# Attention stage of a decoder layer: value products in two halves of 256 queries, five banks shared by score tiles and outputs

## The chip, the cores and the metric

One core of a Trainium2 chip runs the program. The metric is the device time in microseconds of one execution; the kernel before has a median of 1156.47 us in three timed runs (1155.84 to 1157.19).

The engines are TensorE (PE, and PEld for its weight loads), VectorE (DVE), ScalarE (ACT), GpSimd (POOL) and SyncE (SP, which here only issues DMAs). Each works through its own list of instructions in order, and they wait for one another by semaphores. PSUM, where matmuls write, has eight banks; one bank holds 128 rows of 512 fp32 numbers.

## The reference, cut to what matters

```python
# x (4, 1024, 256); 16 heads of 16; ctx (4, 64, 256)
q, k, v = split(layernorm(x) @ W_qkv + b_qkv)
energy  = einsum('bqhe,bkhe->bqhk', q, k)
attn    = softmax(energy, axis=-1) / sqrt(256)
out     = einsum('bihv,bvhd->bihd', attn, v).reshape(B, N, E)
x = x + out @ W_out + b_out                        # self-attention: the stage of this change
x = x + cross_attention(layernorm(x), ctx)
x = x + ffn(layernorm(x))                          # ternary weights, gelu, layernorm over 1024
```

The softmax needs the greatest score of every query. The kernel computes all scores twice: once with queries as rows, for the maxima alone, and once with keys as rows, for the exponentials.

## The kernel before

**Stages.** Until about 127 us (of the profiled execution) the first layernorm and the projection to q, k and v run, with a first share of the maxima. The attention stage follows, until about 815 us. Then come cross-attention and feed-forward in eight chunks of 512 rows. The change touches the attention stage only.

**Units.** There are 4 x 4 groups (batch, group of four heads g), in each two *half groups* of 512 queries (qc), in each 8 blocks of 128 keys (kb). A *unit* U is one key block of one half group: 256 units, 8 in a half group (KB = 8), 32 half groups (HALVES). In unit U:

- `values(U)` adds the products of four heads' probabilities with the values into the outputs of the half group. Four heads go side by side, each with 32 weight columns, into 32 of the 128 rows of bank 4. They are in fp32, and each matmul shows as two records.
- `scores(U + 1, k)`, k = 0 to 3, computes the scores of the next unit, keys by queries, one bank each of three (0, 1, 2). ScalarE turns each into probabilities (`exps`, line 770), in two buffers `prob` (even and odd units).
- `max_tile(t)`, four in each unit, computes scores as queries by keys for a later half group (LEAD = 56 tiles ahead). VectorE reduces each to its row maxima (`reduce_tile`, line 1075). The tiles use a ring of four banks (3, 5, 6, 7).

A score or tile matmul uses only 48 or 50 rows of the array, heads 0 and 2 in the lower strip of 64 rows and heads 1 and 3 in the upper one. Two neighbouring matmuls of opposite strips run at the same time (a *pair* in what follows). Scores come in the order of heads 1, 0, 3, 2 (`ST_HEADS`), tiles alternate 0, 1.

**The row of maxima.** After the last tile of a half group VectorE combines and splits its maxima in three small steps (`split_max`, behind three reductions, in units with U % 8 = 2). TensorE transposes them into one more bank of the tile ring (`max_transpose`, in units with U % 8 = 4, ahead of the unit's first tile, for half group U // 8 + 1), ScalarE copies the result to `mt` (`m_copy`, line 763), and SP writes it by four DMAs as extra rows under the queries (`m_rows`, line 417). `scores` of the first unit of a half group waits for these (`m_loaded`), so that the score matmul subtracts the maxima by itself.

**Outputs.** When a half group is over, ScalarE copies bank 4 to `ot` (line 837, between exp 2 and exp 3 of the next unit), and SP writes it to DRAM by five DMAs (`o_write`). SP's order is m_rows(h + 1), o_write(h), m_rows(h + 2), and so on.

**Waits that matter.** `values(U)` waits for all four exps of its unit. The score n (4U + k) waits until the exp of score n - 3 has read its bank. The first exp of unit U + 1 waits for `values(U - 1)`, whose buffer it overwrites. `max_tile` waits until its bank's last user has been read.

**TensorE's order** is written out by hand (the loop over U): tile 0, score 0, tile 1, score 1, tile 2, score 2, values(U), score 3, tile 3. From LAST_ROWS = 243 on there are no more tiles, and weights of later stages are prepared between the units; score 3 then comes ahead of values. ScalarE also does four `abs_part` in units 72 to 78 (line 781), a step of the weights' quantisation.

Of the kernel before, what the change touches and what calls it, by code (L numbers as in the profile page):

```python
# [96 lines left out]
EARLY_TILES = 2 * EARLY_PAIRS * (NCH - EARLY)  # L97
LEAD = EARLY_TILES
LAST_ROWS = GROUPS * UNITS - 13
TAIL_OUT = LAST_ROWS + 4  # L100
TAIL_T2 = GROUPS * UNITS - 3
TILES = GROUPS * MAXT
# [34 lines left out]
ST_BEFORE = {n: max(k for k in range(n - 4, n) if k >= 0 and ST_BANK[k] == ST_BANK[n])  # L137
             for n in range(3, EXPS) if n != ST_TAIL + 3}

MAX_BANKS = (3, 5, 6, 7)  # L140
MAX_RING = []
for t in range(EARLY_TILES, TILES):
    if t % HALF == 8:
        MAX_RING.append(("rows", t // HALF - 1))
    MAX_RING.append(("tile", t))
MAX_RING.append(("rows", HALVES - 1))
MAX_BANK = {use: MAX_BANKS[n % 4] for n, use in enumerate(MAX_RING)}
MAX_BANK["rows", 0] = 2
MAX_BEFORE = {use: MAX_RING[n - 4] for n, use in enumerate(MAX_RING) if n >= 4}


def build(nc, x, ctxT, wqkv, bqk, bv, wout, bout, wqT, bq2, wkT, bk2, wvT, bv2, woT, bo2,
# [10 lines left out]
    with ctx:  # L163
# [573 lines left out]
        def _(act):  # L737
# [22 lines left out]
            def m_copy(f):  # L760
                act.wait_ge(m_transposed, f + 1)
                act.wait_ge(m_loaded, 16 * HG * f)
                act.activation(mt[:].bitcast(F32R), ps[0:PARTS * 16, MAX_BANK["rows", f], 0:P], ACT.Copy).then_inc(m_copied, 1)

            def exps(U, lo, hi):

                for n in range(4 * U + lo, 4 * U + hi):
                    j = ST_HEADS[n % 4]
                    act.wait_ge(st_done, n + 1)
                    act.activation(prob[:, U % 2, j // 2, j % 2, :], ps[:, ST_BANK[n], :], ACT.Exp).then_inc(exp_done, 1)  # L770

            def abs_part(i):

                w, h = (w_fc, w_p)[i // 2], i % 2
                if i == 0:
                    act.wait_ge(f_weights, F_LOADS)
                    for m in range(4):
                        act.wait_ge(parts_written[m], 16 * NCH)
                else:
                    act.wait_ge(abs_summed, i)  # L780
                act.activation(kbd[:].rearrange("p b n -> p (b n)")[:, 0:F], w[:].rearrange("p k n -> p (k n)")[:, h * F:(h + 1) * F], ACT.Abs,
                               accum_out=abs_sum[:, h, i // 2:i // 2 + 1]).then_inc(abs_summed, 1)
# [29 lines left out]

            exps(0, 0, 4)
            for U in range(GROUPS * UNITS):
                if U % KB == 4 and U // KB + 1 < HALVES - 1:
                    m_copy(U // KB + 1)
                if U == LAST_ROWS:
                    m_copy(HALVES - 1)
                if U % 2 == 0 and 72 <= U < 80:
                    abs_part(U // 2 - 36)  # L820
                if U in (90, 94):
                    raw, w = ((w_k2, w_q2), (w_v2, w_o2))[U // 4 - 22]
                    act.wait_ge(raw_loaded, 16 * 2)
                    act.activation(w[:, 0].bitcast(F32R), raw[:], ACT.Copy).then_inc(w_high, 1)
                if U + 1 < GROUPS * UNITS:
                    act.wait_ge(pv_done, U)
                    exps(U + 1, 0, 3)
                if U == TAIL_T2:
                    t2_copy(0, 0)
                    t2_copy(0, 1)  # L830
                if U == GROUPS * UNITS - 1:
                    act.wait_ge(prep_done, PREP_STEPS - 2)
                    q2_copy(0, 0)
                if U % KB == KB - 1:
                    act.wait_ge(pv_done, U + 1)
                    act.wait_ge(o_written, O_WRITES * (U // KB))
                    act.activation(ot[:], ps[:, 4, :], ACT.Copy).then_inc(o_copied, 1)
                if U + 1 < GROUPS * UNITS:
                    exps(U + 1, 3, 4)

# [180 lines left out]
        def _(dve):  # L1021
# [50 lines left out]
            def reduce_tile(t):  # L1072
                dve.wait_ge(max_mm_done, t + 1)
                group, qc, j, blk, half = max_place(t)
                dve.tensor_reduce(maxes[:, qc, j * BLK + blk, half:half + 1], ps[:, MAX_BANK["tile", t], :], AX.X,  # L1075
                                  ALU.max).then_inc(max_reduced, 1)
                if t % HALF < 3:
                    split_max(t // HALF - 1, t % HALF)
# [372 lines left out]
        def _(pe):  # L1451
# [36 lines left out]
            def score_tile(bank, t):  # L1488

                group, qc, j, blk, half = max_place(t)  # L1490
                g, q0 = group % NG, qc * CH + blk * P
                pe.matmul(ps[:, bank, :], stack(Qs[g], j, STACK, slice(q0, q0 + P)),  # L1492
                          stack(Ks[g], j, STACK, slice(half * 512, (half + 1) * 512)),
                          start=True, stop=True).then_inc(max_mm_done, 1)
# [72 lines left out]

            def max_bank(kind, n):  # L1570

                if (kind, n) in MAX_BEFORE:
                    kind0, n0 = MAX_BEFORE[kind, n]
                    pe.wait_ge(max_reduced if kind0 == "tile" else m_copied, n0 + 1)
                return MAX_BANK[kind, n]

            def max_tile(t):

                if t >= TILES:
                    return  # L1580
                if t % HALF == 8:
                    max_transpose(t // HALF - 1)
                if t % MAXT == 0:
                    b, g = divmod(t // MAXT, NG)
                    pe.wait_ge(group_loaded[g], GROUP_LOADS * (b + (g > 0)))
                score_tile(max_bank("tile", t), t)

            def max_transpose(f):

                r = max_bank("rows", f)  # L1590
                pe.wait_ge(m_split, f + 1)
                pe.transpose(ps[:, r, 0:P], msp[:], ident[:]).then_inc(m_transposed, 1)

            def scores(U, k):

                group, s = divmod(U, UNITS)
                if group == NG * B:
                    return
                g, (qc, kb) = group % NG, divmod(s, KB)
                n, j = 4 * U + k, ST_HEADS[k]  # L1600
                if kb == 0 and k == 0:
                    pe.wait_ge(m_loaded, 16 * HG * (U // KB + 1))
                if n in ST_BEFORE:
                    pe.wait_ge(exp_done, ST_BEFORE[n] + 1)
                elif n >= ST_TAIL:
                    pe.wait_ge(max_reduced, TILES)
                    pe.wait_ge(m_copied, HALVES)
                pe.matmul(ps[:, ST_BANK[n], :], stack(Ks[g], j, ROWS, slice(kb * P, (kb + 1) * P)),  # L1608
                          stack(Qs[g], j, ROWS, slice(qc * CH, (qc + 1) * CH)), start=True, stop=True).then_inc(st_done, 1)

            def values(U):

                group, s = divmod(U, UNITS)
                b, g = divmod(group, NG)
                kb = s % KB
                pe.wait_ge(exp_done, 4 * U + 4)
                if kb == 0 and U:
                    pe.wait_ge(o_copied, U // KB)
                for j in range(HG):
                    v = ((b * KB + kb) * H + g * HG + j) * VCOL  # L1620
                    i = pe.matmul(ps[32 * j:32 * j + 32, 4, :], V_all[:, v:v + 32],  # L1621
                                  prob[:, U % 2, j // 2, j % 2, :], start=(kb == 0), stop=(kb == KB - 1))
                i.then_inc(pv_done, 1)

            freed = {"t2": (t2_low_done, 2), "q2": (q2_copied, 2), "s": (less_done, 8), "pt": (pt_copied, 8), "val": (o2_low_done, 2),
                     "o2": (x2_added, 2), "out": (x1_added, 2), "t3": (t3_low, 2)}
# [61 lines left out]
            scores(0, 3)  # L1688
            for U in range(GROUPS * UNITS):
                t = LEAD + 4 * U  # L1690
                if U == LAST_ROWS:
                    max_transpose(HALVES - 1)
                max_tile(t)
                scores(U + 1, 0)
                max_tile(t + 1)
                scores(U + 1, 1)
                if U == 0:
                    pe.wait_ge(max_reduced, EARLY_TILES)
                max_tile(t + 2)
                scores(U + 1, 2)  # L1700
                if U == 0:
                    pe.wait_ge(parts_ready, 4 * NCH)
                if U > LAST_ROWS:
                    scores(U + 1, 3)
                if U == GROUPS * UNITS - 1:
                    q2(0, 0)
                values(U)
                if LAST_ROWS < U <= LAST_ROWS + 3:
                    prepare(U - LAST_ROWS - 1)
                if TAIL_OUT <= U < TAIL_OUT + 2:  # L1710
                    out_proj(0, U - TAIL_OUT)
                if U == TAIL_T2:
                    t2(0, 0)
                    t2(0, 1)
                if U <= LAST_ROWS:
                    scores(U + 1, 3)
                max_tile(t + 3)


            pe.wait_ge(exp_done, EXPS)  # L1720
            def x_scores(c, t):
# [236 lines left out]
```

## Time and profile before

| | us |
|---|---|
| median of three runs | 1156.47 |
| profiled execution | 1160.71 |
| its span, first to last instruction | 1158.9 |
| mean granted TensorE clock in it | 0.992 |
| PE busy | 1122.6 |
| DVE busy | 989.9 |
| ACT busy | 873.8 |
| POOL busy | 339.5 |

The span has 19,267 instructions. Matmuls are pipelined and the ends of their records are modelled, so a record's start says more than its length: the time that a matmul costs is the distance to the next start. The engines' busy time is the union of their records. In a timeline, a piece with "x4" is four neighbouring instructions of one kind, and the text in brackets gives the idle time before the piece and what ended it.

### The profile page before, as it was taken

What the parts mean: (1) busy time and instruction counts of PE and PEld (TensorE: products, weight loads), DVE (VectorE), ACT (ScalarE), POOL (GpSimd) and SP (SyncE); (2) the same over time, 40 slices, a digit from 0 to 9 for tenths busy, and PEclk for the clock granted to TensorE, in tenths of its full rate; (3) what the DMA queues carried; (4) which work ended last, traced back from release to release, by engine and by line L of the source; (5) the groups of instructions that cost most, each with busy time, mean ns of one, the idle gap of its engine ahead of it and who ended that gap; (6) DMA issues with size and microseconds to landing.
All of it is one profiled execution on the core that took longest, in us unless ns stands there. A gap on an engine that the chain in (4) does not pass through costs nothing. (4 is left out here: it accounts for less than half of the span.)

```text
span 1158.9 us, 19267 instructions
## 1 busy us (share of the span) xinstructions
PE 1122.6 (97%) x6760; PEld 597.8 (52%) x6760; DVE 989.9 (85%) x1863; ACT 873.8 (75%) x1620; POOL 339.5 (29%) x511
## 2 busy tenths in 40 slices
PE   8989999999999999999999999999889999999987
PEld 6544333333333333333333333334668788788776
DVE  5678899999999998999999999977797789778843
ACT  4312588888898887888888888877568989899875
POOL 2124001210210220220220200002458676767535
PEclk9999999999999998999999999999999999999999
DMA  5888204453312321422331400012211201200001
GB/s 181 255 222 245 76 7 65 82 138 45 61 34 38 61 47 25 79 42 30 63 51 21 72 6 7 11 50 78 62 55 56 76 19 56 74 20 20 1 20 37
DMA packets 45936, 75.00 MB, mean 65 GB/s; under 512 B 10128, under 2 KB 23824, under 8 KB 45840
## 3 DMA queue, kind: packets, MB, share of 16 engines
q0 software_dynamic: 9648, 27.27, 13.7%
q1 hardware_dynamic: 36192, 46.50, 13.6%
q8 instruction: 54, 0.88, 0.3%
q14 instruction: 42, 0.34, 0.1%
HBM read 47.53 MB, written 25.69 MB: 63 GB/s over the span
## 5 line engine op out<-in xcount | busy, mean ns | idle before, releaser
L1075 DVE TENSOR_REDUCE maxes<-ps 128x1 f32<-128x512 f32 x968 | 607.2, 684 | 33.3 <-PE ps L1492 17.4
L770 ACT ACTIVATE prob<-ps 128x512 f32<-128x512 f32 x1024 | 532.1, 603 | 121.6 <-PE ps L1608 120.1
L1608 PE MATMUL ps<-Qs,Ks 50*128 50x512 f32 x1024 | 378.7, 453 | 4.3 <-ACT prob L770 2.0
L1608 PEld LDWEIGHTS ps<-Qs,Ks 50*128 50x128 f32 x1024 | 169.0, 186 | 310.5 <-ACT prob L770 298.6
L1492 PE MATMUL ps<-Ks,Qs 48*128 48x512 f32 x1024 | 324.4, 434 | 4.0 <-DVE maxes L1068 2.6
L1621 PE MATMUL ps<-prob,V_all 128*32 128x512 f32 x2048 | 274.9, 609 | 0.0
L1492 PEld LDWEIGHTS ps<-Ks,Qs 48*128 48x128 f32 x1024 | 167.7, 187 | 51.8 <-DVE maxes L1068 15.9
L396 POOL DMA_DIRECT2D Qs<-qk_scratch x90 | 44.6, 503 | 467.6 <-PE ps L1621 467.4
L641 POOL TENSOR_TENSOR pe_<-pe_,rsum 128x512 f32<-128x512 f32 x64 | 66.8, 1046 | 62.7 <-DVE rsum L1306 62.7
L757 ACT ACTIVATE parts<-ps,b_qk 128x512 fp32r<-128x512 f32 x32 | 22.0, 688 | 68.6 <-PE ps L1453 68.6
L1621 PEld LDWEIGHTS ps<-prob,V_all 128*32 128x32 f32 x2048 | 40.4, 108 | 63.7 <-ACT prob L770 42.8
L1269 DVE TENSOR_REDUCE nmx<-ps 128x8 f32<-128x512 f32 x64 | 43.1, 674 | 30.2 <-PE ps L1731 29.6
L1453 PE MATMUL ps<-t_fc,xn3T 128*128 128x512 f32 x256 | 66.3, 401 | 0.2 <-DVE xn3T L1337 0.2
L1821 PE MATMUL ps<-t_p,fT 128*128 128x256 f32 x448 | 64.4, 288 | 0.9 <-DVE fT L1345 0.9
L1453 PE MATMUL ps<-xnT_a,w_qkv 128*128 128x512 f32 x128 | 61.2, 611 | 0.0
L595 POOL TENSOR_TENSOR x_b<-x_in,b_out 128x1024 f32<-128x1024 f32 x8 | 19.1, 2391 | 129.0 <-DMA x_in<-in_x 129.0
L1821 PEld LDWEIGHTS ps<-t_p,fT 128*128 128x128 f32 x448 | 55.8, 188 | 1.6 <-DVE fT L1345 1.4
L1453 PEld LDWEIGHTS ps<-t_fc,xn3T 128*128 128x128 f32 x256 | 45.8, 188 | 14.7 <-issue 5.9
L1297 DVE TENSOR_REDUCE psum<-pe_ 128x8 f32<-128x512 f32 x64 | 42.5, 663 | 9.3 <-ACT pe_ L853 8.6
L853 ACT ACTIVATE pe_<-pe_ 128x512 f32<-128x512 f32 x64 | 39.6, 628 | 11.3 <-DVE pe_ L1279 11.1
L862 ACT ACTIVATE pT<-ps 128x512 f32<-128x512 f32 x64 | 36.9, 596 | 14.5 <-PE ps L1743 13.8
L1345 DVE SCALAR_TENSOR_TENSOR fT<-ps,ln_w,fT 128x512 fp32r<-128x512 f32 x56 | 40.7, 739 | 8.0 <-ACT fT L941 7.9
(165 smaller groups left out, 1351.1 us busy)
## 6 DMA issues: line engine op xcount, KB each, us to landing
qk_scratch<-parts SPq DMA_DIRECT2D x32, 512.0 KB, 5.4
Qs<-qk_scratch POOLq DMA_DIRECT2D x90, 128.0 KB, 5.1
Ks<-qk_scratch POOLq DMA_DIRECT2D x90, 128.0 KB, 7.4
o_scratch<-ot SPq DMA_DIRECT2D x128, 32.0 KB
x_in<-in_x SPq DMA_DIRECT2D x8, 512.0 KB, 6.7
on_raw<-o_scratch SPq DMA_DIRECT2D x8, 512.0 KB
r_raw<-r_scratch SPq DMA_DIRECT2D x16, 256.0 KB
xa<-in_x POOLq DMA_DIRECT2D x7, 512.0 KB, 4.9
```

Source lines behind the costliest of these rows:

```text
L396: queue.dma_start(dst[lo:lo + D, :, :], heads[r]).then_inc(loaded[g], 16)
L641: pool.tensor_tensor(p, p, rsum[:, i, :, None].broadcast_to([P, 8, CTX]), ALU.mult).then_inc(p_ready, 1)
L770: act.activation(prob[:, U % 2, j // 2, j % 2, :], ps[:, ST_BANK[n], :], ACT.Exp).then_inc(exp_done, 1)
L1075: dve.tensor_reduce(maxes[:, qc, j * BLK + blk, half:half + 1], ps[:, MAX_BANK["tile", t], :], AX.X, ALU.max).then_inc(max_reduced, 1)
L1269: dve.tensor_reduce(nmx[:, i, :], ps[:, BANK["s", c, i], :].rearrange("p (h t) -> p h t", h=8), AX.X, ALU.max, negate=True).then_inc(nmx_d ...
L1297: dve.tensor_reduce(psum[:, i, :], pe_[:, i, :].rearrange("p (h t) -> p h t", h=8), AX.X, ALU.add).then_inc(psum_done, 1)
L1345: dve.scalar_tensor_tensor(out=f_part(place, 1).bitcast(F32R), in0=ps[:, r, :], scalar=ln_w[:, t:t + 1], in1=f_part(place, 0), op0=ALU.mul ...
L1453: return pe.matmul(o, lhsT, rhs, start=(k == 0), stop=(k == n - 1), **kw)
L1492: pe.matmul(ps[:, bank, :], stack(Qs[g], j, STACK, slice(q0, q0 + P)), stack(Ks[g], j, STACK, slice(half * 512, (half + 1) * 512)), start= ...
L1608: pe.matmul(ps[:, ST_BANK[n], :], stack(Ks[g], j, ROWS, slice(kb * P, (kb + 1) * P)), stack(Qs[g], j, ROWS, slice(qc * CH, (qc + 1) * CH)) ...
L1621: i = pe.matmul(ps[32 * j:32 * j + 32, 4, :], V_all[:, v:v + 32], prob[:, U % 2, j // 2, j % 2, :], start=(kb == 0), stop=(kb == KB - 1))
L1821: i = pe.matmul(ps[:, 6 + blk // 2, (blk % 2) * E:(blk % 2 + 1) * E], f_part(ft_bank(c, t)[1], part)[:, blk * P:(blk + 1) * P].bitcast(F32 ...
```

## The change

Only the attention stage changes.

1. `values` takes a range of query columns. In units 0 to 243 it is called twice, for queries 0 to 255 and 256 to 511, with tiles and scores before, between and behind; the tail keeps the whole product.
2. TensorE's order becomes: values low, tile 0, tile 1, tile 2, score 2, score 3 of unit U + 1, score 0 of unit U + 2, values high, tile 3, score 1 of unit U + 2. In units with U % 8 = 0 or 5 tile 2 comes behind values high.
3. The outputs no longer keep bank 4. Banks 3 to 7 are five; each half group's outputs hold one, and the other four form the ring of tiles and maxima. When a new half group takes the next bank of the ring, the old one's bank joins the ring, behind its copy.
4. The transpose of the maxima comes at the end of units with U % 8 = 4.
5. ScalarE does exps 0 and 1 of the next unit first, then abs_part, weight copy, `m_copy` (units with U % 8 = 5 in place of 4) and the copy of outputs (U % 8 = 0, for the half group that is over), then exp 2 and exp 3. The abs_parts stand in units 74, 76, 78 and 79.

```diff
+ABS_UNITS = (74, 76, 78, 79)
-MAX_BANKS = (3, 5, 6, 7)
...
+def ring_uses(U):
+    uses = [("out", U // KB)] if U % KB == 0 and U else []
+    uses += [("tile", t) for t in range(LEAD + 4 * U, min(LEAD + 4 * U + 4, TILES))]
+    if U % KB == 4:
+        uses.append(("rows", U // KB + 1))
+    return uses
+RING = [3, 5, 6, 7]
+RING_BANK = {("out", 0): 4}
+for U in range(LAST_ROWS):
+    for use in ring_uses(U):
+        r = RING.pop(0)
+        RING_BANK[use] = r
+        if r in ring_last:
+            RING_BEFORE[use] = ring_last[r]
+        ring_last[r] = use
+        if use[0] == "out":
+            kept = RING_BANK["out", use[1] - 1]
+            RING.append(kept)
+            ring_last[kept] = ("out", use[1] - 1)
+        else:
+            RING.append(r)
...
 # ScalarE
+            def out_copy(h):
+                act.wait_ge(pv_done, KB * (h + 1))
+                if h:
+                    act.wait_ge(o_written, O_WRITES * h)
+                act.activation(ot[:], ps[:, RING_BANK["out", h], :], ACT.Copy).then_inc(o_copied, 1)
             for U in range(GROUPS * UNITS):
-                if U % KB == 4 and U // KB + 1 < HALVES - 1:
-                    m_copy(U // KB + 1)
                 if U == LAST_ROWS:
                     m_copy(HALVES - 1)
-                if U % 2 == 0 and 72 <= U < 80:
-                    abs_part(U // 2 - 36)
+                if U + 1 < GROUPS * UNITS:
+                    act.wait_ge(pv_done, U)
+                    exps(U + 1, 0, 2)
+                if U in ABS_UNITS:
+                    abs_part(ABS_UNITS.index(U))
...
+                if U % KB == 5 and U < LAST_ROWS:
+                    m_copy(U // KB + 1)
+                if U % KB == 0 and 0 < U < LAST_ROWS:
+                    out_copy(U // KB - 1)
                 if U + 1 < GROUPS * UNITS:
-                    act.wait_ge(pv_done, U)
-                    exps(U + 1, 0, 3)
+                    exps(U + 1, 2, 3)
...
-                if U % KB == KB - 1:
-                    act.wait_ge(pv_done, U + 1)
-                    act.wait_ge(o_written, O_WRITES * (U // KB))
-                    act.activation(ot[:], ps[:, 4, :], ACT.Copy).then_inc(o_copied, 1)
+                if U % KB == KB - 1 and U > LAST_ROWS:
+                    out_copy(U // KB)
                 if U + 1 < GROUPS * UNITS:
                     exps(U + 1, 3, 4)
 # TensorE
-            def values(U):
+            def values(U, lo, hi):
...
                 pe.wait_ge(exp_done, 4 * U + 4)
-                if kb == 0 and U:
-                    pe.wait_ge(o_copied, U // KB)
+                r = RING_BANK["out", U // KB]
+                if kb == 0 and lo == 0:
+                    ring_bank("out", U // KB)
                 for j in range(HG):
                     v = ((b * KB + kb) * H + g * HG + j) * VCOL
-                    i = pe.matmul(ps[32 * j:32 * j + 32, 4, :], V_all[:, v:v + 32],
-                                  prob[:, U % 2, j // 2, j % 2, :], start=(kb == 0), stop=(kb == KB - 1))
-                i.then_inc(pv_done, 1)
+                    i = pe.matmul(ps[32 * j:32 * j + 32, r, lo:hi], V_all[:, v:v + 32], prob[:, U % 2, j // 2, j % 2, lo:hi],
+                                  start=(kb == 0 and lo == 0), stop=(kb == KB - 1 and hi == CH), skip_group_check=True)
+                if hi == CH:
+                    i.then_inc(pv_done, 1)
...
             for U in range(GROUPS * UNITS):
                 t = LEAD + 4 * U
+                if U == 0:
+                    (tiles 0 to 2 and scores 0 and 1 of unit 1)
                 if U == LAST_ROWS:
                     max_transpose(HALVES - 1)
-                max_tile(t)
-                scores(U + 1, 0)
-                max_tile(t + 1)
-                scores(U + 1, 1)
...
-                values(U)
+                    pe.wait_ge(o_copied, HALVES - 2)
+                if U <= LAST_ROWS:
+                    late = U and U % KB in (0, 5)
+                    values(U, 0, CH // 2)
+                    if U:
+                        max_tile(t)
+                        max_tile(t + 1)
+                        if not late:
+                            max_tile(t + 2)
+                    scores(U + 1, 2)
+                    scores(U + 1, 3)
+                    scores(U + 2, 0)
+                    values(U, CH // 2, CH)
+                    if late:
+                        max_tile(t + 2)
+                    max_tile(t + 3)
+                    scores(U + 2, 1)
+                    if U % KB == 4 and U < LAST_ROWS - KB + 2:
+                        max_transpose(U // KB + 1)
...
-                if U <= LAST_ROWS:
-                    scores(U + 1, 3)
-                max_tile(t + 3)
```

`scores` itself is unchanged: its first call in a half group still waits for `m_loaded`.

## Rows read from the trace of the kernel before

**Rows 1.** The page, busy time of each engine and its share of the span
```profile
PE 1122.6 (97%) x6760; PEld 597.8 (52%) x6760; DVE 989.9 (85%) x1863; ACT 873.8 (75%) x1620; POOL 339.5 (29%) x511
```

**Rows 2.** Busy us and counts by engine, granted clock, DMA share, in 100 us
```profile
400.00:500.00 100.00, 98.57 (x592) 38.01 (x588) 93.44 (x159) 79.12 (x157) 14.38 (x26) 0.97 0.26 46
```

**Rows 3.** Timeline of PE: start, us, what, merged pieces; one unit of attention
```profile
521.13 1.07 PE L1621 MATMUL ps<-prob,V_all 128*32 128x512 f32 x8
522.13 0.50 PE L1608 MATMUL ps<-Qs,Ks 50*128 50x512 f32 x1
...
522.47 0.62 PE L1608 MATMUL ps<-Qs,Ks 50*128 50x512 f32 x2
522.70 0.63 PE L1492 MATMUL ps<-Ks,Qs 48*128 48x512 f32 x2
523.31 0.50 PE L1608 MATMUL ps<-Qs,Ks 50*128 50x512 f32 x1
523.74 1.06 PE L1621 MATMUL ps<-prob,V_all 128*32 128x512 f32 x8
```

**Rows 4.** Timeline of ACT, two units on from there
```profile
522.66 2.07 ACT L770 ACTIVATE prob<-ps 128x512 f32<-128x512 f32 x4 [0.54 <-PE ps L1608]
525.27 0.60 ACT L770 ACTIVATE prob<-ps 128x512 f32<-128x512 f32 x1 [0.54 <-PE ps L1608]
525.77 0.25 ACT L763 ACTIVATE mt<-ps 32x128 fp32r<-32x128 f32 x1
```

**Rows 5.** Timeline of DVE, reductions with a step of split_max
```profile
543.13 0.68 DVE L1075 TENSOR_REDUCE maxes<-ps 128x1 f32<-128x512 f32 x1
543.73 0.17 DVE L1094 SCALAR_TENSOR_TENSOR msp<-mrow,msp 128x16 fp32r<-128x16 f32 x1
543.81 1.28 DVE L1075 TENSOR_REDUCE maxes<-ps 128x1 f32<-128x512 f32 x2
```

**Rows 6.** Timeline of SP's queue: m_rows of two half groups
```profile
526.04 2.57 SPq L417 DMA_DIRECT2D Qs<-mt  x4
...
547.12 2.57 SPq L417 DMA_DIRECT2D Qs<-mt  x4
```

**Rows 7.** Groups by line: abs_part; then PE's timeline, values around one
```profile
L781 ACT ACTIVATE kbd<-w_fc 128x1024 f32<-128x1024 f32 x2 | 2.1, 1054 | 0.0
L781 ACT ACTIVATION_READ_ACCUMULATOR kbd<-w_fc 128x1 f32 x2 | 0.4, 198 | 0.0
...
321.15 1.06 PE L1621 MATMUL ps<-prob,V_all 128*32 128x512 f32 x8
...
324.14 1.06 PE L1621 MATMUL ps<-prob,V_all 128*32 128x512 f32 x8
```

**Rows 8.** Line L1453's forms: count, ns least/median/greatest, first and last start
```profile
L1453 PE MATMUL ps<-w_qkv,xnT_a x128: 379/379/634, 11.8 to 117.7; 128*128 128x256 f32 x128
...
L1453 PE MATMUL ps<-xnT_a,w_qkv x128: 592/592/1220, 13.6 to 126.5; 128*128 128x512 f32 x128
```

**Rows 9.** Timeline in the tail: four score matmuls without wait, then values
```profile
782.91 0.73 PE L1608 MATMUL ps<-Qs,Ks 50*128 50x512 f32 x4
...
783.57 0.16 PEld L1621 LDWEIGHTS ps<-prob,V_all 128*32 128x32 f32 x8 [0.36 <-issue]
```

**Rows 10.** Timeline of PE: transpose of the maxima among the pairs
```profile
525.17 0.33 PE L1592 MATMUL ps<-ident,msp 128*128 128x128 f32 x1
525.43 0.50 PE L1492 MATMUL ps<-Ks,Qs 48*128 48x512 f32 x1
```

**Rows 11.** m_rows: issues of line L417; then the last window with its packets
```profile
L417 SPq DMA_DIRECT2D Qs<-mt x4: 597/610/623, 526.0 to 528.0; - x4
...
529.30:529.40 0.10, 0.10 (x4) 0.00 (x0) 0.10 (x2) 0.10 (x1) 0.00 (x0) 1.00 0.09 26
```

**Rows 12.** Timeline of SP's queue: a write, and the issue that waited for it
```profile
816.34 0.56 SPq L473 DMA_DIRECT2D s_scratch<-ot  x1
818.08 0.34 SPq L515 DMA_DIRECT2D s_c<-s_scratch  x1
```

More of the change, by code:

```diff
@@ L138 @@
              for n in range(3, EXPS) if n != ST_TAIL + 3}
-MAX_BANKS = (3, 5, 6, 7)
[L141 to L149, printed above, removed]
+def ring_uses(U):
[6 more added lines that the diff above has]
+RING_BANK = {("out", 0): 4}
+RING_BEFORE = {}
+ring_last = {}
+for U in range(LAST_ROWS):
[11 more added lines that the diff above has]
+            RING.append(r)
+RING_BANK["rows", HALVES - 1] = RING[0]
+RING_BEFORE["rows", HALVES - 1] = ring_last[RING[0]]
+RING_BANK["out", HALVES - 1] = RING_BANK["out", HALVES - 2]
+RING_BEFORE["out", HALVES - 1] = ("out", HALVES - 2)
+RING_BANK["rows", 0] = 2
 def build(nc, x, ctxT, wqkv, bqk, bv, wout, bout, wqT, bq2, wkT, bk2, wvT, bv2, woT, bo2,
@@ L762, in m_copy @@
                 act.wait_ge(m_loaded, 16 * HG * f)
-                act.activation(mt[:].bitcast(F32R), ps[0:PARTS * 16, MAX_BANK["rows", f], 0:P], ACT.Copy).then_inc(m_copied, 1)
+                act.activation(mt[:].bitcast(F32R), ps[0:PARTS * 16, RING_BANK["rows", f], 0:P], ACT.Copy).then_inc(m_copied, 1)
             def exps(U, lo, hi):
@@ L1074, in reduce_tile @@
                 group, qc, j, blk, half = max_place(t)
-                dve.tensor_reduce(maxes[:, qc, j * BLK + blk, half:half + 1], ps[:, MAX_BANK["tile", t], :], AX.X,
+                dve.tensor_reduce(maxes[:, qc, j * BLK + blk, half:half + 1], ps[:, RING_BANK["tile", t], :], AX.X,
                                   ALU.max).then_inc(max_reduced, 1)
@@ L1566, in prepare, with ring_bank @@
                 i.then_inc(prep_mm, 1)
[L1570 to L1575, printed above, removed]
+            def ring_bank(kind, n):
+                if (kind, n) in RING_BEFORE:
+                    kind0, n0 = RING_BEFORE[kind, n]
+                    pe.wait_ge({"tile": max_reduced, "rows": m_copied, "out": o_copied}[kind0], n0 + 1)
+                return RING_BANK[kind, n]
             def max_tile(t):
@@ L1580, in max_tile @@
                     return
-                if t % HALF == 8:
-                    max_transpose(t // HALF - 1)
                 if t % MAXT == 0:
@@ L1585, in max_tile @@
                     pe.wait_ge(group_loaded[g], GROUP_LOADS * (b + (g > 0)))
-                score_tile(max_bank("tile", t), t)
+                score_tile(ring_bank("tile", t), t)
             def max_transpose(f):
-                r = max_bank("rows", f)
+                r = ring_bank("rows", f)
                 pe.wait_ge(m_split, f + 1)
@@ L1690, in _ @@
                 t = LEAD + 4 * U
+                if U == 0:
+                    max_tile(t)
+                    scores(1, 0)
+                    max_tile(t + 1)
+                    scores(1, 1)
+                    pe.wait_ge(max_reduced, EARLY_TILES)
+                    max_tile(t + 2)
+                    pe.wait_ge(parts_ready, 4 * NCH)
                 if U == LAST_ROWS:
                     max_transpose(HALVES - 1)
-                max_tile(t)
-                scores(U + 1, 0)
-                max_tile(t + 1)
-                scores(U + 1, 1)
[L1697 to L1703, printed above, removed]
-                    scores(U + 1, 3)
-                if U == GROUPS * UNITS - 1:
-                    q2(0, 0)
-                values(U)
+                    pe.wait_ge(o_copied, HALVES - 2)
[3 more added lines that the diff above has]
+                    if U:
+                        max_tile(t)
+                        max_tile(t + 1)
+                        if not late:
+                            max_tile(t + 2)
+                    scores(U + 1, 2)
+                    scores(U + 1, 3)
+                    scores(U + 2, 0)
+                    values(U, CH // 2, CH)
+                    if late:
+                        max_tile(t + 2)
+                    max_tile(t + 3)
+                    scores(U + 2, 1)
+                    if U % KB == 4 and U < LAST_ROWS - KB + 2:
+                        max_transpose(U // KB + 1)
+                else:
+                    for k in range(2 if U == LAST_ROWS + 1 else 0, 4):
+                        scores(U + 1, k)
+                    if U == GROUPS * UNITS - 1:
+                        q2(0, 0)
+                    values(U, 0, CH)
                 if LAST_ROWS < U <= LAST_ROWS + 3:
```

## Prediction

> **What bounds the kernel now.** I read the page's busy times first: PE 97%, DVE 85%, ACT 75% of the span [rows 1]. A busy PE is no proof of a bound, so next came the stretches: in 100 us in the middle of the attention stage PE is busy for 98.6, DVE for 93.4 and ACT for 79.1 [rows 2]. Then the timeline of one unit, engine by engine. TensorE starts values(U) at 521.13, takes 1.00 us until the first score matmul at 522.13, issues pairs of matmuls of opposite strips at 522.13, 522.47 and 522.70, then holds the last score matmul until 523.31 and starts the next values at 523.74 [rows 3]. That is 2.61 us a unit. ScalarE's fourth exp of that unit starts at 522.66, and 0.65 later TensorE goes on; ScalarE does four exps at a pitch of (2.07 - 0.60)/3 = 0.49 and then waits about half a microsecond [rows 4]. So the period is a ring of four links, not an engine: exp 3 to the held score matmul 0.65, that to values 0.43, values 1.00, score matmul to exp 3 0.53; sum 2.61. VectorE alone would need less: two reductions back to back take 1.28, a pitch of 0.60, so 2.40 for four, and the three steps of split_max add 0.08 each (reduction at 543.13, split at 543.73, next at 543.81) [rows 5].
>
> A half group is 8 units. Its m_rows DMAs start at 526.04 and 547.12, so its period is 21.08 us [rows 6]: 8 x 2.61 = 20.88, and 0.20 for the transpose and the copy of outputs. Units with an abs_part take 2.99 (321.15 to 324.14) [rows 7].
>
> **The change, part by part.** Time zero is the start of a unit's first half of values.
>
> *Half products.* A 512-column fp32 record lasts 592 ns and a 256-column one 379 [rows 8], 0.213 apart. A value product makes two records for each head (eight in a unit) and the four heads run side by side, so 256 columns fewer save 0.427, and half a product takes 1.00 - 0.427 = 0.573. Ends: 0.50 (exact half) and 0.68 (0.11 more, if a weight load shows once more). I take 0.573; two halves cost 1.15 where one whole cost 1.00.
>
> *Changing between pairs and values.* The first pair after values takes 0.34, a further pair 0.23 [rows 3]. In the tail four score matmuls without a wait, two pairs, stand between 782.91 and 783.57 [rows 9]: 0.66 = 0.34 + 0.32, so the last pair before values takes 0.32. A lone pair between two such changes takes 0.43: one follows values at 523.74 + 1.00 = 524.74, and the transpose behind it starts at 525.17 [rows 3, 10].
>
> > Rows 3 and 9 show that a pair costs 0.09 more where values follow. The Trainium skill (TensorEngine Tiling, Key Properties) says that changing the tiling mode drains the engine. It speaks against this change, which doubles those changes; were a change free, the unit would be that of rival C.
>
> The new ordinary unit on TensorE: values low 0.573; tiles 0 and 1 0.34; tile 2 with score 2 0.23; score 3 with the next unit's score 0 0.32; values high 0.573; tile 3 with score 1 0.43. Sum 2.47. Strips alternate along this order, so all of these are pairs.
>
> *The ring of waits.* Exp 3 to values 0.65; values low 0.573; first pair 0.34; score 2 to exp 2 0.43 (0.53 less the 0.11 by which a first pair after values is slower than a later one); exp 2 to exp 3 0.49. Sum 2.48. The old ring is cut from 2.61 to 2.48, and TensorE itself is late next, 0.01 behind; VectorE (2.40, or 2.43 with its splits) has 0.05 to spare, ScalarE (1.96) plenty. The ring of banks costs nothing in these units: a tile of the next unit asks for the bank of the same tile of this one, 2.48 later, and its reduction is over about 1.1 to 2.0 after its matmul.
>
> *Unit 4 of a half group* has the transpose between score 1 and the next values: 0.26 (525.17 to 525.43) [rows 10], so 2.47 + 0.26 = 2.73. *Units 0 and 5* put tile 2 behind values high, because "out" or "rows" takes a bank: 0.573 + 0.34 + 0.23 + 0.32 + 0.573 + 0.34 + 0.32 = 2.70. ScalarE's copies start at 0.82, after exp 1, and end by 1.31; exp 2 cannot start before 0.573 + 0.34 + 0.43 = 1.34, so they are hidden. Their cover is that gap; without it a unit would gain up to 0.49.
>
> *The row of maxima.* This is the step that is moved against its own consumer. The transpose now ends unit 4, and m_copy comes in unit 5 behind both first exps. Counted from unit 4: exp 3 at 1.83, exps 0 and 1 at 2.32 and 2.81, m_copy at 3.31, 0.25 long [rows 4]; that is 0.83 after the start of unit 5 (2.73). Behind it SP issues four DMAs of 0.61, from 526.04 to 528.0 [rows 6, 11]. Their last packets run until 529.4 [rows 11]. When a wait lets go after that is not shown for them; for the 8 KB s_scratch write, issued at 816.34 with SP waiting for it, the next issue came at 818.08, 1.74 later [rows 12]. So the row has landed 0.03 + 1.96 + 1.74 = 3.73 after m_copy: unit 5 + 4.56. Ends: 3.40 (no delay after the last packet) to 4.4. Score 0 of the next half group waits for it. It was issued in unit 7, about 7 us after the copy; now it stands in the middle of unit 6, at 2.70 + 0.573 + 0.34 + 0.23 = 3.84 of unit 5. It waits 0.72, and then is a lone matmul that had no weights loaded ahead: 0.43 to values instead of 0.32. Together 0.83, all on TensorE's path; queued behind it are values high, tile 3, score 1 and the whole next unit, and VectorE runs empty. Unit 6 takes 3.30. Nothing gives that back, since TensorE has no slack afterwards. 30 half groups meet it; the last row (m_rows 31) keeps its distance in the tail.
>
> *Sum.* Units 1, 2, 3, 7: 4 x 2.48 = 9.93; unit 4 2.73; units 0 and 5 5.40; unit 6 3.30: 21.36, against 21.08: +0.28 a half group, x30 = +8.4 us. The abs parts: 1.05 of activation and 0.20 of accumulator reading [rows 7] start at 0.82 and end at 2.07, 0.73 after exp 2 could start. It shows in full in units 74 and 79, 0.5 of it in 76 (beside the transpose), not in 78 (beside the wait): 1.9 against 4 x 0.38 = 1.5 before, +0.4. First unit and tail keep their work: 0, at most 1 us either way. Total +8.8.
>
> The profiled execution took 1160.7 us with a span of 1158.9, so it would become 1169.5. It is 4.2 above the median of the runs, 1156.47: its clock averages 0.97 in 400 to 500 us [rows 2], a stretch at 1.2 GHz that the timed runs need not have. To the median the sum adds the same: 1165.3.
>
> **The rivals.**
> A, faster: the row is in place when it is asked for. For it: only 0.72 us of 3.73 are missing, and the delay after the last packet is taken from a write to another memory. Against it: the packets alone end 0.4 after the score wants the row. Then a half group is 21.36 - 0.83 = 20.53, 0.55 less than now: 16.5 us, less 0.4: 1140. It decides from a landing 3.0 after m_copy. If the wait is only half as long, 1152 to 1157 comes out, where the verdict is no change.
> B, slower by more: halves nearer the upper end. At 0.62 each, 16 of them add 0.75 a half group, 23 us: 1188. For it: no row shows 32-column products of 256 columns, and eight more weight loads come to each unit. Against it: eight such loads take 0.16 now. A landing at 4.4 adds 0.67 x 30 = 20 us as well. More stretches at 1.2 GHz would add up to 4.2 us each, the distance of this profiled execution, which has one in this stage, from the median.
> C, VectorE becomes the bound: halves at 0.50 and changes that cost nothing, 4 x 0.23 + 1.00 = 1.92 on TensorE. Then 32 x 0.60 + 0.24 = 19.4, some 19.7 with a gap or two: 1.4 less, 42 us: 1114. The row's wait, which then would be longer, and rows 9 speak against it.
>
> **How the numbers follow.** Forecast (slower by 3 to 17 us) 0.48; B 0.17; A 0.21; C 0.04; the forecast's terms cancelling to within 0.2% (2.3 us, about what a measurement of this kernel can tell from no change) 0.10. That gives faster 0.25, same 0.10, slower 0.65. The likeliest case alone holds 1159 to 1174. The range takes in A's end and most of B: 1140 to 1186.
>
> **What would show it.** In the trace after: values halves 0.57 apart from what follows; ordinary units at 2.46 to 2.50; units 0 and 5 at 2.70; the first score matmul of each half group held until a DMA lands, 0.6 to 0.9 us, 30 times, with VectorE idle behind it; VectorE's busy share of the stage no higher than now. I am wrong if that wait is missing (A), if halves take over 0.62 (B), or if units come at 2.43 with VectorE never idle (C).

## The result and the profile after

The changed kernel takes 1174.25 us (median of four runs, 1168.88 to 1180.07), the kernel before 1156.83 beside it: ratio 1.0149, 95% interval 1.0092 to 1.0206. It is 17.4 us slower; 8.8 were forecast. The time lies inside the range (1140 to 1186), and just outside the 1159 to 1174 of the likeliest case alone. Ratios here leave out runs that spent long stretches at 1.2 GHz; where that matters it is said.

The page after, its busy times and three groups of instructions:

```profile
PE 1132.0 (96%) x8712; PEld 616.4 (52%) x8712; DVE 990.2 (84%) x1863; ACT 870.7 (74%) x1620; POOL 338.7 (29%) x511
...
L1110 DVE TENSOR_REDUCE maxes<-ps 128x1 f32<-128x512 f32 x968 | 607.8, 682 | 50.6 <-PE ps L1527 48.9
...
L1655 PE MATMUL ps<-prob,V_all 128*32 128x256 f32 (+1 forms) x4000 | 329.0, 401 | 0.0
L1641 PE MATMUL ps<-Qs,Ks 50*128 50x512 f32 x1024 | 299.4, 423 | 12.2 <-DMA Qs<-mt 11.0
```

VectorE and ScalarE are busy as long as before [rows 1]; the loss is idle time. VectorE's reductions now have 50.6 us of idle time before them, 48.9 of it ended by a tile of TensorE (33.3 and 17.4 before), and a releaser appears that was not there: the DMAs of the row of maxima. The waits of 200 to 700 us (in the columns: us in all, times, longest) show it for both TensorE rows:

```profile
PEld ps L1641 <- DMA Qs<-mt: 18.9, 23, 0.9
...
PE ps L1641 <- DMA Qs<-mt: 9.0, 23, 0.5
```

It comes 23 times, once in each half group of that stretch. TensorE's timeline from unit 1 to unit 7 of one half group and into the next, values low at 529.65, 532.15, 534.67, 537.18, 539.90, 542.61:

```profile
529.65 0.64 PE L1655 MATMUL ps<-prob,V_all 128*32 128x256 f32 x8
530.22 0.73 PE L1527 MATMUL ps<-Ks,Qs 48*128 48x512 f32 x3
530.56 0.62 PE L1641 MATMUL ps<-Qs,Ks 50*128 50x512 f32 x3
531.11 0.64 PE L1655 MATMUL ps<-prob,V_all 128*32 128x256 f32 x8
531.68 0.49 PE L1527 MATMUL ps<-Ks,Qs 48*128 48x512 f32 x1
531.68 0.49 PE L1641 MATMUL ps<-Qs,Ks 50*128 50x512 f32 x1
532.15 0.64 PE L1655 MATMUL ps<-prob,V_all 128*32 128x256 f32 x8
...
539.64 0.33 PE L1625 MATMUL ps<-ident,msp 128*128 128x128 f32 x1
539.90 0.64 PE L1655 MATMUL ps<-prob,V_all 128*32 128x256 f32 x8
...
542.61 0.64 PE L1655 MATMUL ps<-prob,V_all 128*32 128x256 f32 x8
543.17 0.73 PE L1527 MATMUL ps<-Ks,Qs 48*128 48x512 f32 x3
543.52 0.62 PE L1641 MATMUL ps<-Qs,Ks 50*128 50x512 f32 x2
544.52 0.49 PE L1641 MATMUL ps<-Qs,Ks 50*128 50x512 f32 x1 [0.38 <-DMA Qs<-mt]
```

The first seven lines are unit 1 in the form that the prediction laid out: 0.57, pairs, 0.57, a lone pair of 0.47, 2.50 in all against 2.61 in [rows 3]. In unit 6 the third pair misses its second half: score 0 of the next half group could have started with score 3 at 543.75 and starts at 544.52. ScalarE and SP in the same place:

```profile
540.47 0.26 ACT L789 ACTIVATE mt<-ps 32x128 fp32r<-32x128 f32 x1
```

```profile
540.76 2.57 SPq L443 DMA_DIRECT2D Qs<-mt  x4
```

m_copy ends 0.83 after unit 5 begins at 539.90, as forecast; the score goes on 544.52 - 540.76 = 3.76 after the first issue (3.70 forecast). Unit by unit of a half group, us (medians over the half groups of the profiled execution; before, a unit is one pass of the loop and ends where its own values start):

| unit (mod 8) | before | forecast | after |
|---|---|---|---|
| 1, 2, 3, 7 | 2.61 | 2.48 | 2.51 |
| 4 (transpose) | 2.74 | 2.73 | 2.72 |
| 0, 5 (tile 2 deferred) | 2.70, 2.61 | 2.70 | 2.69, 2.70 |
| 6 (row's wait) | 2.61 | 3.30 | 3.33 |
| half group | 21.08 | 21.36 | 21.49 |

So 30 x 0.41 = 12.3 us come from the half groups. Most of the rest goes with the clock. The four runs lie in the order of their mean granted clocks: 1168.88 at 0.997, 1171.12 at 0.995, 1177.38 at 0.989, 1180.07 at 0.988. The kernel before was timed 56 more times beside the experiments; its four runs at 0.997 took 1155.9 to 1159.5, median 1156.2. At that clock the change therefore costs about 12.7, with a single run of the changed kernel to go by. The other 4.7 go with a lower mean clock, 0.992 against 0.995 in the middle of those 56. With four runs it is not shown that the change itself lowers the clock. In the profiled execution one stretch shows it, 130 to 150 us, just behind the start of the stage, after and before:

```profile
130.00:150.00 20.00, 20.00 (x115) 6.74 (x107) 11.23 (x21) 10.71 (x20) 0.00 (x0) 0.50 0.07 27
```

```profile
130.00:150.00 20.00, 20.00 (x119) 7.79 (x122) 17.61 (x32) 15.18 (x31) 0.00 (x0) 0.91 0.08 28
```

The third number from the end is the clock. At 0.50 VectorE gets 21 instructions done, 18 of them reductions; at 0.91 it gets 32 done, 29 of them reductions.

### The profile page after: what moved, and what is told of

The parts are those of the page before. It is cut to its first block and busy times, and to the rows that moved or that the text cites. A ratio compares the mean times of both kernels' runs of the same rounds, so it can differ in the third digit from the quotient of the medians.

```text
span 1175.5 us, 23171 instructions
## 1 busy us (share of the span) xinstructions
PE 1132.0 (96%) x8712; PEld 616.4 (52%) x8712; DVE 990.2 (84%) x1863; ACT 870.7 (74%) x1620; POOL 338.7 (29%) x511
## 5 line engine op out<-in xcount | busy, mean ns | idle before, releaser
L1110 DVE TENSOR_REDUCE maxes<-ps 128x1 f32<-128x512 f32 x968 | 607.8, 682 | 50.6 <-PE ps L1527 48.9
L1655 PE MATMUL ps<-prob,V_all 128*32 128x256 f32 (+1 forms) x4000 | 329.0, 401 | 0.0
L1641 PE MATMUL ps<-Qs,Ks 50*128 50x512 f32 x1024 | 299.4, 423 | 12.2 <-DMA Qs<-mt 11.0
L1527 PE MATMUL ps<-Ks,Qs 48*128 48x512 f32 x1024 | 302.5, 483 | 3.3 <-DVE maxes L1103 2.6
L1527 PEld LDWEIGHTS ps<-Ks,Qs 48*128 48x128 f32 x1024 | 117.0, 185 | 223.3 <-DVE maxes L1110 151.3
L1641 PEld LDWEIGHTS ps<-Qs,Ks 50*128 50x128 f32 x1024 | 154.2, 187 | 49.0 <-DMA Qs<-mt 23.8
L1655 PEld LDWEIGHTS ps<-prob,V_all 128*32 128x32 f32 x4000 | 79.1, 108 | 151.7 <-issue 89.4
```

Of the source, the lines that this page charges most:

```text
L1655: i = pe.matmul(ps[32 * j:32 * j + 32, r, lo:hi], V_all[:, v:v + 32], prob[:, U % 2, j // 2, j % 2, lo:hi], start=(kb == 0 and lo == 0), s ...
```

## The experiments

**The row of maxima one unit earlier.** The changed kernel with

```diff
-    if U % KB == 4:                                   # ring_uses
+    if U % KB == 3:
-                if U % KB == 5 and U < LAST_ROWS:     # m_copy
+                if U % KB == 4 and U < LAST_ROWS:
-                    late = U and U % KB in (0, 5)
+                    late = U and U % KB in (0, 4)
-                    if U % KB == 4 and U < LAST_ROWS - KB + 2:
+                    if U % KB == 3 and U < LAST_ROWS - KB + 2:
```

> The changed kernel with the row of maxima one unit earlier: transpose at the end of units with U % 8 = 3, m_copy in unit 4, and the deferred tile 2 in units 0 and 4. Theory (the half group is TensorE's sum plus a wait for the row's DMAs, of which unit 6 pays 0.86 us): the row has landed 1.8 us before score 0 asks, unit 6 falls from 3.36 to 2.50, a half group from 21.49 to 20.63 us, against 21.08 before; 30 x 0.86 = 26 us less than the changed kernel (about 1148), some 8 us below the kernel before. Rival (the row's wait only covers another wait, VectorE's tiles or the exps, that comes out when it is gone): a half group of 21.2 or more, at least 1165. Rival (the loss is the clock at the stage's start): the same time as the changed kernel.

1145.36 us, ratio to before 0.991 (0.9884 to 0.9937), which leaves out one of the nine runs, 1225.08 at a mean clock of 0.919. SP's queue gives the period of a half group, 20.63:

```profile
515.24 2.67 SPq L443 DMA_DIRECT2D Qs<-mt  x4
535.87 2.57 SPq L443 DMA_DIRECT2D Qs<-mt  x4
```

In the waits of 200 to 700 us the DMAs of the row no longer release anything, and 28.9 us are gone against the changed kernel, 26 of them forecast from the half group. At one and the same mean clock, 0.997, it is 24 (1144.3 and 1145.4 against 1168.9); the rest is clock again. While the clock holds, the order of halves is a gain of 1%; the place of the row turned it into a loss. Both rivals fall.

**No deferral of tile 2**, in the changed kernel (`late = False`):

> The changed kernel with tile 2 always ahead of values high (no deferral in units 0 and 5). Theory: unit 5 falls from 2.70 to 2.50, but score 0 of the next half group is then asked for 0.2 earlier while the row lands when it did, so unit 6 grows by 0.2; in unit 0 tile 2 waits about 0.2 for VectorE, which is what the deferral costs. Half group 21.4 to 21.5, time within 3 us of the changed kernel. Rival (the deferral is a cost of its own, not tied to the row's wait): 30 x 0.4 = 12 us less. Rival (VectorE is the bound there): up to 6 us more.

1176.06, ratio 1.0165 (1.0121 to 1.0208), half group 21.64, a little over the 21.5 that I expected. Units 0 and 5 take 2.84 and 2.63, unit 6 3.40: the 0.07 that unit 5 gains (not 0.2) is given back in the row's wait, and unit 0 loses 0.15.

**Both at once**, the early row and no deferral:

> Row of maxima one unit earlier and no deferral of tile 2. Theory: without the row's wait behind it the deferral's 0.2 in the unit behind the transpose is now gained: half group 20.63 - 0.2 = 20.4, 6 us less than the kernel with the early row alone, about 1142. Rival (tile 2 waits for VectorE in both units): no difference from the early row alone.

1153.53, ratio 0.9973 (0.995 to 0.9995): 8 us slower than the early row alone, where I expected 6 us faster. The weight loads of unit 0 show why:

```profile
533.18 0.19 PEld L1527 LDWEIGHTS ps<-Ks,Qs 48*128 48x128 f32 x2 [0.41 <-DVE maxes L1110]
533.74 0.18 PEld L1527 LDWEIGHTS ps<-Ks,Qs 48*128 48x128 f32 x1 [0.38 <-DVE maxes L1110]
533.75 0.29 PEld L1641 LDWEIGHTS ps<-Qs,Ks 50*128 50x128 f32 x3
534.41 0.16 PEld L1655 LDWEIGHTS ps<-prob,V_all 128*32 128x32 f32 x8 [0.36 <-issue]
```

Tile 2 (the single load, at 533.74) is held for its bank, and score 2 stands behind it in the queue, on the ring of waits. Values high comes 534.41 - 533.18 = 1.23 after tile 0; in the ordinary unit ahead it comes after 0.90, so 0.33 is lost. Deferring costs 0.2, not deferring 0.34 in unit 0 and 0.25 behind the transpose (half group 20.85 against 20.64). I had VectorE's reduction of the last tile over 0.1 to 0.2 too early.

**What halving alone costs.** The kernel before, each product as two halves right behind one another:

```diff
-                for j in range(HG):
...
+                for lo, hi in ((0, CH // 2), (CH // 2, CH)):
+                    for j in range(HG):
...
+                        i = pe.matmul(ps[32 * j:32 * j + 32, 4, lo:hi], V_all[:, v:v + 32], prob[:, U % 2, j // 2, j % 2, lo:hi],
+                                      start=(kb == 0 and lo == 0), stop=(kb == KB - 1 and hi == CH), skip_group_check=True)
```

> The kernel before with each unit's product with values issued as two halves of 256 columns one right behind the other, nothing else moved. It prices what halving itself costs. Theory: 2 x 0.57 in place of 1.00 in the ring of waits, so an ordinary unit goes from 2.61 to 2.75 or 2.76 and the whole by 256 x 0.147 = 38 us at most, about 1193. If the second half's weight loads hide behind the first half (no change of mode between them), only 0.04 a unit or less, under 10 us: 1157 to 1167; then the cost of a half is not the halving but the change between pairs and values. If a 32-column product costs one weight load more than the rows said, 60 us.

1158.48, ratio 1.0017 (1.0004 to 1.0031):

```profile
523.59 1.07 PE L1622 MATMUL ps<-prob,V_all 128*32 128x256 f32 x16
524.59 0.50 PE L1608 MATMUL ps<-Qs,Ks 50*128 50x512 f32 x1
```

Sixteen records take the 1.00 us that eight took in [rows 3], and the 1193 of my theory did not come; its second branch did. So halving as such costs next to nothing, 0.04 a half group (21.12 against 21.08). The 0.15 a unit that the prediction put on halves, and the 0.20 on the pairs, are then both the price of going from values to pairs and back once more.

**Is the ring of waits the bound?** The changed kernel with the whole product first (`values(U, 0, CH)` for the low half, the high half taken out):

> The changed kernel's order of tiles, scores, banks and copies, but the whole product with values (512 columns) where the low half stood, and nothing where the high half stood. TensorE does less work a unit (2.1 us in place of 2.47). Theory (a ring of waits exp 3, values, first pair, score 2, exp 2, exp 3 decides): 0.65 + 1.00 + 0.34 + 0.46 + 0.49 = 2.94 an ordinary unit; the transpose and the row's wait hide beside it; half group about 23.6, the whole about 60 us over the changed kernel, near 1235. Rival (TensorE's own time decides in the changed kernel): faster than the changed kernel, a half group under 21.

1234.76 (two runs), ratio 1.0659 (1.0607 to 1.0712), half group 23.62, a unit 2.93:

```profile
525.82 1.07 PE L1655 MATMUL ps<-prob,V_all 128*32 128x512 f32 x8
526.81 0.73 PE L1527 MATMUL ps<-Ks,Qs 48*128 48x512 f32 x3
527.15 0.63 PE L1641 MATMUL ps<-Qs,Ks 50*128 50x512 f32 x3
527.62 0.40 PE L1527 MATMUL ps<-Ks,Qs 48*128 48x512 f32 x1
528.26 0.50 PE L1641 MATMUL ps<-Qs,Ks 50*128 50x512 f32 x1 [0.24 <-ACT prob L796]
528.75 1.06 PE L1655 MATMUL ps<-prob,V_all 128*32 128x512 f32 x8
```

TensorE does less and takes longer, because it waits for exps twice. The expected 1235 came from five links of the ring: it is the bound as soon as one of them grows.

**Halves without the new banks.** In the kernel before, with `values(U, lo, hi)` of the change, still in bank 4:

```diff
...
+                if U <= LAST_ROWS:
+                    values(U, 0, CH // 2)
+                    scores(U + 1, 3)
+                    max_tile(t + 3)
+                    values(U, CH // 2, CH)
+                else:
+                    values(U, 0, CH)
-                values(U)
...
-                if U <= LAST_ROWS:
-                    scores(U + 1, 3)
-                max_tile(t + 3)
```

> The kernel before with one edit: values in two halves with score 3 and tile 3 between them; banks, copies and the row of maxima stay. Theory: exp 3 can start 1.10 after the unit's start, 0.4 earlier than before, so the old ring of waits is open, and TensorE's own sum 0.57 + 0.43 + 0.57 + 0.34 + 0.23 + 0.32 = 2.46 is the unit. The transpose adds 0.26, the copy of outputs (which ScalarE does ahead of exp 3) about 0.33 at the end of a half group: 20.3 a half group, 0.8 less than before, about 24 us: 1133. Rival (the pairs' tiles then come too late or too close for VectorE): 2.5 a unit and 20.9 a half group, 1150. Rival (halving gains nothing without the new banks): as before, 1157.

1158.46 where 1133 was expected, ratio 0.9999 (0.9969 to 1.0028). Ordinary units are at 2.47 as expected, but a half group at 20.85:

```profile
523.06 0.64 PE L1621 MATMUL ps<-prob,V_all 128*32 128x256 f32 x8
...
524.21 0.39 PE L1492 MATMUL ps<-Ks,Qs 48*128 48x512 f32 x1
524.91 0.50 PE L1608 MATMUL ps<-Qs,Ks 50*128 50x512 f32 x1 [0.32 <-ACT prob L770]
525.34 0.64 PE L1621 MATMUL ps<-prob,V_all 128*32 128x256 f32 x8
```

The copy of outputs pushes exp 3 to 524.26 (ScalarE's timeline), and score 2 waits for exp 3 as in the old ring: 0.8 at each end of a half group, where I had counted 0.33. That leaves 30 x 0.23 = 7 us of gain, and a lower clock takes it: the ten runs have 0.979 to 0.996, and the one at 0.996 took 1151.84.

**The copy behind exp 3**, on top of that:

```diff
-                if U % KB == KB - 1:
+                if U + 1 < GROUPS * UNITS and U <= LAST_ROWS:
+                    exps(U + 1, 3, 4)
+                if U % KB == KB - 1:
...
-                if U + 1 < GROUPS * UNITS:
+                if U + 1 < GROUPS * UNITS and U > LAST_ROWS:
                     exps(U + 1, 3, 4)
```

> The same, and ScalarE copies a half group's outputs behind exp 3 instead of ahead of it. Theory: the copy ends 2.3 after the last unit's start, before the next values low (2.46), so the 0.33 at the end of each half group go: 19.95 a half group, 10 us less than the kernel that only splits, about 1123; VectorE's 19.6 is then next. Rival (VectorE is already the bound at about 20.2 with its gaps): within 3 us of the kernel that only splits.

Half group 20.05 (19.95 expected), ratio 0.9789 (0.9749 to 0.9829) from two of four runs, 1131.36 and 1136.51. The other two, 1268.71 and 1453.73, had granted clocks of 0.867 and 0.733. Work of the attention stage in the profiled one, at either clock:

```profile
380.00:420.00 40.00, 40.00 (x388) 16.09 (x386) 39.78 (x71) 34.32 (x69) 5.81 (x13) 1.00 0.29 48
426.00:700.00 274.00, 274.00 (x1516) 96.40 (x1518) 163.91 (x275) 142.92 (x267) 23.54 (x48) 0.50 0.18 30
```

**The slow step of VectorE.** The clock fell there at 425.5, 2.4 us behind the end of a step of split_max that took 2.76 us; TensorE had waited 1.59 for a tile because of it:

```profile
420.41 2.76 DVE L1089 TENSOR_TENSOR mrow<-maxes 128x16 f32<-128x16 f32 x1
```

```profile
423.83 0.49 PE L1494 MATMUL ps<-Ks,Qs 48*128 48x512 f32 x1 [1.59 <-DVE maxes L1077]
```

```profile
420.62 1.29 POOL L576 TENSOR_TENSOR w_q<-w_k,w_q 128x512 fp32r<-128x512 f32 x1
421.86 1.27 POOL L576 TENSOR_TENSOR w_o<-w_v,w_o 128x512 fp32r<-128x512 f32 x1
```

GpSimd's two subtractions of weights end when it ends. The kernel before has the same step at 433.38, 1.80 long, and its fall of the clock at 437.5. The step is slow in eight traces (1.3 to 2.8), in all but the whole product first, where the subtractions come at another time. In three of the eight the clock falls behind it: before, halves without the new banks, copy behind exp 3. Three kernels (before, early row, copy behind exp 3) got one line:

```diff
                 if G == 6:
+                    pool.wait_ge(pv_done, UNITS * (G + 1) + 6)
```

> The kernel before, with GpSimd's two subtractions of weights (w_low) held until six units later, so that they no longer lie beside VectorE's first step of split_max. In every trace but one that step, 16 numbers wide, takes 1.3 to 2.8 us there instead of 0.17, TensorE waits up to 1.6 us for tiles, and in three of the traces the granted clock then falls to 1.2 GHz, for 7, 41 and 321 us. Theory: step and wait go, the half group falls from 22.8 to 21.1, and that fall of the clock with it: 2 to 4 us, 1153 to 1155. Rival (the clock falls there for another reason, the loads of that time): no change.

> The kernel with the early row of maxima and the same six units of delay. Theory: the half group of 21.9 becomes 20.6, 1.2 us, and the timed runs lie closer together: 1143 to 1145. Rival: as the early row alone, 1145 to 1147.

> Halves with a pair between them and the copy behind exp 3, with the same six units of delay. That kernel has a half group of 20.05 us at the full clock but lost its clock for 321 us right after the slow step. Theory: without it no fall at that place, median near 1130, ratio to the kernel before about 0.977. Rival (this denser order loses the clock by itself, the step only chose the moment): long stretches at 1.2 GHz remain, elsewhere, in about half of the runs.

Before: 1155.32, ratio 0.997 (0.9955 to 0.9985). Early row: 1150.5, 0.9926 (0.9891 to 0.996), no gain on the early row alone and not the 1143 to 1145 that I expected; one of its eleven runs, the profiled one of 1255.52 at 0.893, is left out. Copy behind exp 3: 1131.77, 0.9758 (0.9727 to 0.9789), four runs from 1125.78 to 1133.34. No step of split_max is slow any more; the kernel before shows two issues of m_rows 22.9 us apart around that place, and now 21.1:

```profile
415.87 2.57 SPq L417 DMA_DIRECT2D Qs<-mt  x4
436.96 2.60 SPq L417 DMA_DIRECT2D Qs<-mt  x4
```

No fall of the clock follows there in these three profiled executions. But the early-row kernel lost its clock for 259 us in its profiled one, from 131 us on, at the start of the stage. So the slow step is gone for certain, and the kernel before is 2.4 us faster for it. That it triggers the clock is likely and not shown. In the kernel before with plain halves the step took 1.77 and TensorE waited 0.86, and no fall followed. Three traces without the step are few. Falls at the start of the stage came all the same, in all three (3.4 and 6.8 us in the other two). How long a fall lasts stays open: the copy behind exp 3 had two long ones in four runs with the step and none in four without it, too few to tell. The last kernel beats both the kernel before and the changed one, by 2.4% and, against the median of another series, 3.6%.

## Why the prediction was right, point by point

The mechanism is the one forecast, and it gives about 12.7 of the 17.4 us. The rest goes with a lower clock, which the sum put at nothing. The range was wide enough to hold it; that part was luck.

- **The bound before** (ring of waits, 2.61): right. The kernel with the whole product first obeys the same arithmetic to 0.01 us a unit.
- **Half products and changes of mode**: the sizes were right where they were used (0.57, 0.34, 0.32), the cause half wrong. A half costs 0.57 because of the change beside it, not because it is a half.
- **The new ordinary unit**: 2.48 forecast, 2.51 measured. Exp 2 starts 1.37 after the unit (values low at 529.65, exp 2 at 531.02), not 1.34. That is 0.03 in each of four units, and in unit 6 as well.
- **Units 4, 0 and 5**: right to 0.01. That ScalarE's copies hide is right. The reason given for deferring tile 2 was too mild: without it the unit behind the transpose is 0.06 worse and unit 0 0.15.
- **The row of maxima**: right in place, count and size. Unit 6 is 3.33 - 2.51 = 0.82 longer than an ordinary one, 0.83 forecast; moving the row took it away whole.
- **Sum**: +0.28 forecast, +0.41 measured a half group; at equal clocks about 12.7 against 8.8. The mis-sized term is the ring of an ordinary unit: 0.03 too short, five times a half group, thirty times over. A small error in a term that stands 150 times made the sum a third too small.
- **The abs parts**: +0.4 forecast, -0.2 measured. Units 74, 76, 78 and 79 are 0.47, 0.46, 0 and 0.34 longer than their like, 1.3 in all; 0.73 each was forecast for units 74 and 79, and before the four cost 1.5.
- **The clock**, 4.7 us more: named only under rival B ("more stretches at 1.2 GHz"), and it is the part of B that came; the forecast itself gave it no term. The rest of B (halves at 0.62) fell with the halves at 0.57, rival A with the 23 waits, rival C with VectorE's idle time.

## What to carry to other kernels

When a producer of a DMA is moved later and its consumer earlier in one edit, count the time between them first: issues in a row, packets, release. Here they took 3.76 us and 3.0 were free; the 0.8 between cost more than the whole reordering gained (0.44 a half group). Splitting a long matmul to put short ones into it pays only if going from the one kind of matmul to the other and back, about 0.35 us here, is less than the wait that it opens, and a wait for a bank belongs behind what the critical ring needs next.

## What the runs showed of the hardware

- Two products of 256 columns back to back, with no other kind of matmul between them, cost what one of 512 costs (1.00 us for 16 records).
- A 16-column tensor_tensor of VectorE beside GpSimd's 1.3 us tensor_tensors took 1.3 to 2.8 us instead of 0.17, and ended when they did (423.17 and 423.13 above); reductions from PSUM at the same time were not slower (0.68 to 0.69), nor were GpSimd's instructions (1.27 to 1.31 beside the step and away from it). The Trainium skill (SBUF — State Buffer, Who interferes with whom) says that a VectorE instruction with two SBUF inputs contends with a GpSimd one that reads SBUF, and that the order of issue decides which of them blocks. The traces agree that they contend, with the numbers above. On the order they say less: in the copy behind exp 3 VectorE's record starts first (420.41 against 420.62), in the kernel before second (433.38 against 432.62), and VectorE is the one that is held both times; starts on GpSimd are rough.
- The granted clock fell from 2.4 to 1.2 GHz in nine places of the attention stage in these traces, each time 1.6 to 2.1 us behind the end of a pause of TensorE of 0.54 to 1.59 us, and stayed there for anything from 3.4 to 321 us while TensorE had work throughout (busy 274 of 274 us above). The same pauses also passed without a fall: 0.54 at the start of the stage in the early-row kernel, 0.86 behind the slow step with plain halves. The kernels with halves between pairs met the long stretches more often: mean clocks of 0.988 to 0.997 in the changed kernel, 0.979 to 0.996 where only the halves were added, 0.99 to 0.999 in the 56 runs of the kernel before; the two kernels with an early row had one run each, of nine and eleven, at 0.919 and 0.893, and the copy behind exp 3 had 0.867 and 0.733. Why was not settled.
